# Attention values of two head pairs taken together, with turned probabilities of six heads kept

## The diff under test

The values of two pairs are taken one after the other: pairs 0 and 1 after head 5 is turned, 2 and 3 after head 9, 4 and 5 at the image's end. The two pairs use the two halves of bank 5, and one ScalarE copy of 128 x 512 replaces two of 128 x 256. `prob_t` holds six heads in place of four. In the last image four pairs of the output projection, in place of five, come before its last values.

```diff
+TURNED = 6
-        prob_t = sb("prob_t", [P, 4, 2, TOK], F32, early)
+        prob_t = sb("prob_t", [P, TURNED, 2, TOK], F32, early)
...
-                if p:
-                    pe.wait_ge(o_ready, PAIRS * b + p)
+                if p > 1:
+                    pe.wait_ge(o_ready, PAIRS * b + p - p % 2)
                 for sh in range(2):
                     for side in range(2):
                         hd = 2 * p + side
-                        t = mm(bank[side * DH:(side + 1) * DH, 5, 0:TOK], v[:, sh, hd * DH:(hd + 1) * DH], prob_t[:, hd % 4, sh],
-                               start=(sh == 0), stop=(sh == 1))
+                        t = mm(bank[side * DH:(side + 1) * DH, 5, p % 2 * TOK:(p % 2 + 1) * TOK], v[:, sh, hd * DH:(hd + 1) * DH],
+                               prob_t[:, hd % TURNED, sh], start=(sh == 0), stop=(sh == 1))
...
-                    if hd and hd % 2 == 0:
+                    if hd in (5, 9):
+                        values(b, hd // 2 - 2)
                         values(b, hd // 2 - 1)
...
                 if not last:
                     project_k(b + 1, AHEAD - 1)
                     scores(b + 1, 1)
+                    values(b, PAIRS - 2)
                     values(b, PAIRS - 1)
                     turn_probs(b + 1, 0)
                 else:
-                    pe.wait_ge(o_ready, PAIRS * B - 1)
-                    project_out_part(0, 4, range(PAIRS - 1))
+                    values(b, PAIRS - 2)
+                    pe.wait_ge(o_ready, PAIRS * B - 2)
+                    project_out_part(0, 4, range(PAIRS - 2))
                     values(b, PAIRS - 1)
                     pe.wait_ge(x2_lo_ready, 2)
-                    project_out_part(1, 7, range(PAIRS - 1))
+                    project_out_part(1, 7, range(PAIRS - 2))
                     pe.wait_ge(o_ready, PAIRS * B)
-                    project_out_part(0, 4, (PAIRS - 1,)).then_inc(oproj_done, 1)
-                    project_out_part(1, 7, (PAIRS - 1,)).then_inc(oproj_done, 1)
+                    project_out_part(0, 4, range(PAIRS - 2, PAIRS)).then_inc(oproj_done, 1)
+                    project_out_part(1, 7, range(PAIRS - 2, PAIRS)).then_inc(oproj_done, 1)
...
-                if hd >= 4:
-                    sc.wait_ge(pv_done, u - 2 - hd % 2)
-                fn(prob_t[:, hd % 4].rearrange("p s t -> p (s t)"), bank[:, 3, :], ACT.Copy).then_inc(pt_ready, 1)
+                if hd >= TURNED:
+                    sc.wait_ge(pv_done, u - TURNED + 2 - hd % 2)
+                fn(prob_t[:, hd % TURNED].rearrange("p s t -> p (s t)"), bank[:, 3, :], ACT.Copy).then_inc(pt_ready, 1)
 
             def copy_o(b, p):
-                sc.wait_ge(pv_done, HEADS * b + 2 * p + 2)
-                fn(ot[:, p], bank[:, 5, 0:TOK], ACT.Copy).then_inc(o_ready, 1)
+                sc.wait_ge(pv_done, HEADS * b + 2 * p + 4)
+                fn(ot[:, p:p + 2].rearrange("p a t -> p (a t)"), bank[:, 5, :], ACT.Copy).then_inc(o_ready, 2)
...
-                    if hd >= 2 and hd % 2 == 0:
-                        copy_o(b, hd // 2 - 1)
+                    if hd in (6, 10):
+                        copy_o(b, hd // 2 - 3)
                     if hd == 9 and not last:
-                        sc.wait_ge(pv_done, HEADS * b + HEADS // 2)
                         copy_v(4 * b + 5, 0, 0, 7)
...
-                copy_o(b, PAIRS - 1)
+                copy_o(b, PAIRS - 2)
```

## What the kernel has to compute

```python
qkv = x @ W_qkv.T                                  # x: (4, 256, 192), layer-normed
q, k, v = ...                                      # (4, 12, 256, 64) each
logits = jnp.einsum('bhtd,bhsd->bhts', q, k) / SCALE
att = jax.nn.softmax(logits, axis=-1)
o = jnp.einsum('bhts,bhsd->bhtd', att, v)
cat = o.transpose(0, 2, 1, 3).reshape(B, T, 12 * 64)
h = h + cat @ W_out.T
```

## Where the time went without the edit

| what | value |
|---|---|
| time, median of 3 | 421.58 us (420.88 to 422.74) |
| profiled execution: its time, its span | 422.26 us, 420.3 us |
| busy over the span: TensorE, weight load, VectorE, ScalarE | 377.6, 312.4, 235.0, 174.0 us |
| busy from 150 to 170 us (inside attention): TensorE, VectorE, ScalarE | 19.33, 16.04, 16.76 us |
| busy from 190 to 210 us (last image): TensorE, VectorE, ScalarE | 17.09, 15.89, 14.09 us |
| granted clock, whole span | 0.954 of full |
| values (L698), copy of the outputs (L1096) | 192 matmuls 26.9 us busy, 24 copies of 384 to 404 ns |

### Its profile

The page is one execution under the profiler, slowest core; times in us unless marked ns, Lnnn a source line. Parts: engine busy times, 40 slices in busy tenths (PEclk is TensorE's granted clock), DMA queues, the critical chain, the costliest instruction groups (busy, mean ns, idle before and its releaser), DMA issues.

```text
span 420.3 us, 7041 instructions
## 1 busy us (share of the span) xinstructions
PE 377.6 (90%) x2438; PEld 312.4 (74%) x2438; DVE 235.0 (56%) x674; ACT 174.0 (41%) x463; POOL 146.5 (35%) x129
## 2 busy tenths in 40 slices
PE   0697898899999999998897799989999999999985
PEld 0444667677877877786585577979899899899884
DVE  2600564986687587568757379622384484574420
ACT  1152234688478668767624512002222232232221
POOL 7777184002265234000012006700633624534224
PEclk9998558999999999999899889999999999999999
DMA  8961000002356000000000002248427438343012
GB/s 196 367 241 7 1 1 0 2 0 48 106 211 236 0 0 0 0 2 2 2 0 2 0 0 89 100 136 291 129 51 251 159 103 261 127 133 80 6 19 25
DMA packets 14826, 35.55 MB, mean 85 GB/s; under 512 B 3728, under 2 KB 10368, under 8 KB 13520
## 3 DMA queue, kind: packets, MB, share of 16 engines
q1 hardware_dynamic: 8656, 24.73, 17.5%
q0 software_dynamic: 6144, 10.48, 10.1%
HBM read 27.48 MB, written 7.75 MB: 84 GB/s over the span
## 4 chain that ended last, share of the span: by engine, by line
PE 70%; DVE 12%; ACT 6%; issue 4%; DMA 3%; POOL 3%; SPq 2%; ACTq 0%; POOLq 0%; DVEq 0%
PE bank L975 11%; PE bank L520 7%; PE bank L698 5%; PE bank L522 5%; PE bank L521 5%; PE bank L524 5%; PE bank L523 5%; PE bank L682 4%; PE bank L670 4%; PE bank L783 4%; PE bank L571 2%; POOL slots_in L473 2%; DVE wins L1574 2%; DVE negmax L1347 1%; ACT prob L1083 1%
## 5 line engine op out<-in xcount | busy, mean ns | idle before, releaser
L1164 ACT ACTIVATE gate<-bank 128x320 f32<-128x320 f32 (+1 forms) x60 | 28.2, 470 | 84.0 <-PE bank L524 84.0
L1477 DVE TENSOR_TENSOR he<-gate,bank 128x320 f32<-128x320 f32 x48 | 23.4, 487 | 59.9 <-ACT gate L1164 59.9
L975 PE MATMUL bank<-w2e,he 128*128 128x192 f32 (+1 forms) x288 | 50.0, 330 | 2.0 <-issue 1.1
L485 POOL DMA_INDIRECT out_tokens<-ye,wn x24 | 36.6, 1525 | 38.6 <-ACT ye L1196 30.1
L975 PEld LDWEIGHTS bank<-w2e,he 128*128 128x128 f32 (+1 forms) x288 | 43.5, 172 | 6.9 <-issue 4.8
L1083 ACT ACTIVATE prob<-bank,negmax 128x256 f32<-128x256 f32 x96 | 44.5, 472 | 7.9 <-DVE negmax L1347 7.9
L1347 DVE TENSOR_REDUCE negmax<-bank 128x2 f32<-128x512 f32 x48 | 32.9, 685 | 11.6 <-PE bank L670 11.3
L495 POOL TENSOR_SCALAR we<-raw 128x3072 fp32r<-128x3072 f32 x6 | 16.5, 2752 | 53.6 <-PE bank L524 47.1
L383 POOL DMA_INDIRECT g<-in_x,idx_s x32 | 31.2, 976 | 10.3 <-issue 9.4
L682 PE MATMUL bank<-ident,prob 128*128 128x128 f32 x192 | 30.3, 281 | 3.1 <-ACT prob_t L1092 3.0
L1355 DVE TENSOR_SCALAR prob<-prob,rinv 128x256 f32<-128x256 f32 x96 | 30.8, 363 | 1.7
(11 more groups left out here) (230 smaller groups left out, 891.7 us busy)
## 6 DMA issues: line engine op xcount, KB each, us to landing
raw<-in_w SPq DMA_DIRECT2D x8, 1536.0 KB, 6.9
w2e<-in_w SPq DMA_DIRECT2D x6, 576.0 KB, 5.2
slots_in<-empty POOLq DMA_DIRECT2D x4, 645.0 KB, 3.9
xd<-slots_in SPq DMA_DIRECT2D x8, 258.0 KB, 5.0
raw<-in_w POOLq DMA_DIRECT2D x4, 384.0 KB, 3.5
w2e<-in_wqkv SPq DMA_DIRECT2D x1, 1152.0 KB, 6.6
wq_rest<-in_wqkv SPq DMA_DIRECT2D x1, 1152.0 KB, 9.3
w2e<-in_w POOLq DMA_DIRECT2D x2, 576.0 KB, 5.5
```

The lines of the kernel that those rows point to most:

```text
L485: nc.gpsimd.indirect_dma_start(out=out, out_offset=bass.IndirectOffsetOnAxis(ap=wn[0:rows, par, s, 1:2].bitcast(I32), axis=0), in_=ye[0:ro ...
L975: t = mm(bank[0:rows, 2 + (3 * par + s) % 2, 0:D], he[:, m, s * P:s * P + rows], w2e[:, par, m], start=(m == 0), stop=(m == FM - 1))
```

## A guess before measuring

TensorE's order of work was taken to set attention's pace. 4.0 - 0.7 - 1.0 = 2.3 us an image, 6.9 for three, +0.5 for the last, 2 given back: about +5.4, so 427.0 us, between 421.0 and 431.0.

## On the chip

Change in run time: +3.0%.

| | before | after |
|---|---|---|
| time, median | 421.82 us (420.88 to 422.74) | 435.78 us (431.84 to 438.62) |
| ratio | | 1.030, 95% interval 1.020 to 1.040 |
| profiled execution: its time, its span | 422.26, 420.3 us | 437.94, 435.9 us |
| busy: TensorE, VectorE, ScalarE | 377.6, 235.0, 174.0 us | 381.7, 234.9, 172.1 us |
| attention, first scores to first router logits | 147.0 us (66.44 to 213.46) | 158.6 us (64.33 to 222.88) |

The medians, here and for the experiments, are over all runs, and the ratios leave out slow ones (over 1.5% above the fastest of the same kernel): one of four of the changed kernel, 438.62 us, and four of ten of the first experiment, its profiled one (424.75 us) among them.

A forecast was written before the change was run, and what follows sets the result against it.

The forecast's parts named there:

- the removed blocks free little: Heads 2, 4, 6 and 8: without its values, head 3 would still be turned at about 151.9 us, against 151.98.
- The way over three engines: Head 2, third image: scores, maximum, copy of probabilities and turning of head 3 are a 3.87 us latency containing the values.
- the double blocks are pure length: After heads 5 and 9: the four blocks overlap nothing later waited for and delay the next scores, 4 x 1.01 us an image.
- The stall at head 6: Head 6: the only stall of its kind, 0.7 us an image, which the double block covers.
- The joints: First projection matmul after values 0.19 us extra, block start about 0.15; three blocks merged give back 1.0 us an image.
- The slack of 2 us: Some slack in head 4 and a few shorter waits should give back 2 us in all.
- First and last image: First image: 2.3 us more, like the others; last: waits for VectorE around heads 9 to 11 hide most, +0.5 us.
- The other side: If removed blocks shorten heads 2 to 8: 4 x 1.0 + 2.3 us less, about 416 us; faster given 0.14.

The follow-up runs named there:

- the first experiment: The changed kernel with single blocks of values again at heads 2, 4, 6, 8, 10 and the image's end; 422.69 us, ratio 0.998.

## Afterwards

### Why the direction was right and the size too small

**The main cause.** The kernel became slower because the blocks of values were moved out of time in which TensorE had nothing better to do, into places where they delay the next scores. TensorE works through an image head by head, in program order. Between the scores at an even head and the turning of the next, odd head, ScalarE has to copy q, take exponentials and copy the turned probabilities: 3.87 us from the scores of head 2 to the turning of head 3, measured the same before, after, with the same blocks moved one head later, and with the blocks left out. A block placed inside this time costs almost nothing: with the value matmuls of four pairs left out of every image, an image of the loop took 35.06 us in place of 35.53, although TensorE had 3.5 us less to do, and the whole kernel 419.87 us against 421.82. After the turning of an odd head, each block stands ahead of the next scores. With the buffers and copies of before and only four single blocks moved one head later, an image took 38.56 us and the kernel 434.29 us, which is nearly all of the change's loss (38.89 and 435.78 us). With the changed buffers, bank halves and wide copies but the blocks in their old heads it took 35.50 and 422.69 us, the same as before.

**That the removed blocks free little: right.** The prediction said so from the timeline, against the busy time (19.33 of 20 us between 150 and 170 us). In the section of heads 2 and 3 TensorE was busy for all of its 5.31 us and still was not what set its length; without the block it was busy for 4.49 us and the section took 5.30. The Trainium skill, in Perfetto Trace Analysis, section Identifying the Most-Contended Engine, says that TensorE's matmul busy share is not a good measure of how close a kernel is to roofline, and takes the busy share of weight loads (beside the share of peak arithmetic) in its place. In the loop image before, the two shares do differ, 97% and 78% (34.36 and 27.80 of 35.53 us). Which block sets the length was read from neither of them but from the waits: 3.5 us less work gave 0.47 us.

**The way over three engines: right that it hides the block, wrong in its links.** The prediction named scores, maximum and copy as one latency of 3.87 us. The maximum was done at 149.81 us, and ScalarE began to copy q at 150.05, when the projection behind the scores was done; from there ScalarE worked without a gap up to the copy of the probabilities. So it was TensorE and ScalarE that made up the 3.87 us at head 2. At head 6 of the changed kernel, where no projection follows the scores, the maximum was the last thing waited for (the way took 3.39 us). The conclusion did not hang on it.

**That the double blocks are pure length: right.** The prediction took 4 x 1.01 us an image for them. Each double block measured 1.88 us, 3.76 an image, and heads 4 and 5 grew by 1.76 us, heads 8 and 9 by 1.96 us. For single blocks it held only in part: moved one head later they cost 1.01, 0.55, 0.37 and 1.11 us, 3.0 us for four.

**The stall at head 6: right.** TensorE waited 0.67 us there for a copy of ScalarE. The prediction expected the double block to cover 0.7 us an image, and the section of heads 6 and 7 became 0.64 us shorter. The wait at head 6 was gone; where the block of head 6 had stood, TensorE waited 1.23 us at head 7.

**The joints: wrong, the term was mis-sized.** A joint is the time that the start and the end of a block cost. The prediction gave back 1.0 us an image for three merges of blocks: 4.0 - 0.7 - 1.0 = 2.3 us an image. Measured were 3.36 us in the third image and 3.40 in the second. Merging made each double block 0.14 us shorter than two single ones, 0.28 us for two, and nothing else came back. Behind the double block of head 9 the first matmul of the next projection took 0.37 us, where it had taken 0.18 before, so a joint was even moved onto the path. The joints in heads 2, 4, 6 and 8 lay in the same hidden time as the blocks themselves. They were priced as work on TensorE, in the same prediction that had just argued that work there is nearly free. The third merge, at the image's end, cost time: heads 10 and 11 gave 0.60 us by losing their block (which was on the path: the way from the scores to the turning of head 11 fell from 4.73 to 3.72 us), and the image's end took back 0.89 us by gaining it.

**The slack of 2 us: wrong.** The prediction took 2 us off its sum for slack in head 4 and shorter waits, with no row behind it. No run shows this term: no section of the loop image got shorter than before beyond the two already counted, 0.64 us at heads 6 and 7 and 0.60 at heads 10 and 11. The section of heads 4 and 5 grew by all but 0.12 us of its double block. The wait of TensorE for the rests of q and k grew from 1.5 to 7.5 us between 90 and 240 us.

**First and last image.** From its head 2 to the head 2 of the next image the first took 2.95 us more, against the 2.3 us given to it. The last, given 0.5, took 0.87 us more from its head 2 to the router logits. That it was so little is probably in part luck of the clock. The kernel before ran this stretch at a granted clock of 0.94, in 29.82 us, and the changed one at 1.00, in 30.69; the kernel with the changed buffers and the blocks in their old heads ran it at 1.00 too, in 28.53. Against that kernel, at an equal clock, the new places cost 2.2 us there: 1.0 us at heads 4 and 5, and 1.2 from head 8 on. The 0.5 was too small as well.

A further 0.95 us of attention's 11.5 stands before head 2 of the first image, where both kernels have the same program: 10.06 us at a granted clock of 0.83 before, 11.01 at 0.73 after. It is not the blocks': with the blocks in their old heads and the changed buffers this stretch took 11.01 us at 0.73 as well.

**What the miss is made of.** The sum said +5.4 us and the medians +14.0. Of the 8.6 us or so between them, the profiled executions give 2.8 to the three images (measured 9.7, forecast 6.9), 2.0 to the slack that was not there, 0.4 to the last image and 0.95 to the stretch before head 2 of the first. The other 2.5 us lie outside attention.

**The rest, 2.5 of the 14 us, is not settled.** Attention makes 11.5 us. In the profiled executions it also began 2.1 us earlier in the changed kernel (64.33 against 66.44 us). After it, the profiled execution of the changed kernel ran 6.2 us longer to the experts, over stretches in which the program is the same. The table of busy times (the column after GpSimd is the granted clock), first of before, then of after, from the router logits to the ranking and from there to the experts:

```profile
213.46:238.30 24.84, 22.30 (x122) 17.67 (x120) 16.11 (x72) 8.52 (x12) 3.58 (x4) 0.93 0.00 1
238.30:286.93 48.63, 43.54 (x265) 37.32 (x266) 29.16 (x113) 8.17 (x12) 15.91 (x16) 0.96 0.25 77
```

```profile
222.88:250.27 27.39, 25.11 (x122) 20.46 (x120) 15.80 (x72) 8.52 (x12) 3.58 (x4) 0.81 0.00 1
250.27:302.50 52.23, 46.69 (x265) 40.03 (x266) 29.17 (x113) 8.15 (x12) 15.89 (x16) 0.90 0.23 73
```

VectorE, ScalarE and GpSimd have nearly the same busy time in both; TensorE's same matmuls take 22.30 us at a mean clock of 0.93 and 25.11 us at 0.81. From run to run the whole moves with the clock: the changed kernel's two runs at a granted clock of 0.958 and 0.966 took 431.84 and 433.62 us, 10 to 12 us more than the median before, and its two at 0.944 took 437.94 and 438.62. In the profiled executions of the other kernels the two stretches took 24.71 and 48.88 us (blocks in the old heads), 24.85 and 47.08 (blocks left out), 24.74 and 49.02 (pairs 0 and 1 put back), nearly as before or less; with four blocks one head later, the other kernel with a long attention, they took 25.91 and 50.05 us, at 0.87 and 0.93. So the two slowest kernels had the lowest clock there, in one profiled execution each. Whether the change makes the lower clock likelier is not shown.

**The other side.** It was put at about 416 us, if removing blocks shortened heads 2 to 8. Leaving out the work of those blocks entirely shortened an image of the loop by 0.47 us and gave 419.87 us in all, so there was no such gain for another placing of these four blocks to find.

### What to carry to other kernels

Busy time does not say that work is on the path: of an in-order engine ask for each block whether something later waits for it, and what would stand in its place if it were gone. If the distance between two dependent steps over other engines (here 3.87 us from scores to turning) stays the same without the block, it was filler, and both the block and its joints cost next to nothing where they are. Ask it for each block by itself: here the block at head 10 was on the path and those of heads 2 to 8 hardly were (0.47 us an image for all four). Filler was best spread here, one piece into each such latency; gathered into larger batches it left several waits behind and became length ahead of the step that starts the next latency. And compare stretches at the same granted clock: in the last image a lower clock in the kernel before seems to have hidden 1.3 us of the change's cost.

### What the runs showed of the hardware

Sixteen value matmuls in a row took 1.88 us and eight took 1.01, so running two blocks together shortened them by 0.14 us and no more. In the chain that ended last, before the change, the first matmul of a projection of q or k of the third image took 0.31 to 0.32 us behind values and behind scores, 0.12 behind the turning of head 0, and most of its followers 0.12.

The Trainium skill, in Perfetto Trace Analysis, section Matmul Optimizations, says that the matmul engine scales its power with its utilization, and advises to run matmuls back to back in batches. In the loop image of this case no run shows a gain from that: the granted clock was 1.00 with the blocks spread and with them gathered, and even with four of them left out, when TensorE was busy for 30.82 of 35.06 us. In the last image, from its head 2 on, it was 0.94 before and 1.00 after, but 1.00 too with the changed buffers and the blocks in their old heads, so that gain is not tied to the gathering.
